# Cross-attention with a second, turned copy of the context: prepared state, norms and squares in one transformer block

## What was changed

The host hands over three more arrays: the context turned (`ctxT`), the state turned (`xT`), and the identity on its own. ScalarE and VectorE make `XT16` from `ctxT`, with the norm weight on the context instead of on the folded matrix; the rows `X` are still loaded, now behind `wv` and `wihT`. The squares of `ctxT` (GpSimd one part, ScalarE two) are summed over partitions by TensorE against a column of ones. The layer norms ahead of the cross-attention and of the self-attention take their sums over partitions from TensorE, on the turned state. The scale of the state is spread by one matmul with the identity, without the diagonal matrix. GpSimd's `low_weights` wait for the end of the softmax, and the self-attention weights' load (`aqk`) for the end of the preparation, whose memory it shares. The layer norm ahead of the experts stays as it was.

```diff
+            sp.dma_start(xT[:], d["xT"]).then_inc(in_xT, 16)
+            sp.dma_start(cols[:], d["cols"]).then_inc(in_cols, 16)
+            sp.dma_start(ident, d["ident"]).then_inc(in_ident, 16)
+            for k, (t0, t1) in enumerate(stretches):
+                m0, m1 = t0 * P, min(t1 * P, M)
+                sp.dma_start(ctxT[:, :, m0:m1], d["ctxT"][:, :, m0:m1]).then_inc(in_XT[k], 16)
+            sp.dma_start(at["wv"], d["wv"]).then_inc(in_wv, 16)
+            sp.dma_start(at["wihT"], d["wihT"]).then_inc(in_wih, 16)
+            for k, (t0, t1) in enumerate(loads):
+                sp.dma_start(X[:, t0:t1, :, 0:P], d["ctx_main"][:, t0:t1]).then_inc(in_X[k], 16)
...
+            sp.dma_start(at["whhT"], d["whhT"]).then_inc(in_whh, 16)
...
+            sp.wait_ge(XT_lo, 3)
+            sp.wait_ge(sq_pool, 1)
+            sp.wait_ge(sq_act, 2)
             sp.dma_start(aqk32[:], d["aqk"]).then_inc(in_aqk, 16)
...
                 if s:
+
+                    pool.wait_ge(a_done, 3 * s + 3)
                     for k in range((s - 1) * C, s * C):
                         low_weights(k)
...
+            def high_context(k):
...
+                for c in range(C):
+                    ins = act.activation(XT16[:, 0, c, t0 * P:t1 * P], ctxT[:, c, t0 * P:t1 * P], ACT.Copy,
+                                         scale=cols[:, C + c:C + c + 1])
+                    ins.then_inc(XT_hi, 1)
...
+            def context_squares(k):
...
+                for t in range(t0, t1):
+                    for c in range(C):
+                        last = pe.matmul(MS[k][:, t:t + 1], sqT[:, c, t * P:(t + 1) * P], ones[:, 0:1],
+                                         start=(t == t0 and c == 0), stop=(t == t1 - 1 and c == C - 1))
+                last.then_inc(ms_sums, 1)
...
-                pe.wait_ge(diag_done, s + 1)
-                pe.matmul(RB, ones[0:N, :], diag[0:N], start=True, stop=True).then_inc(rb_full, 1)
+                pe.wait_ge(hr_ready, s + 1)
+                pe.matmul(RB, hr[0:N].broadcast_to([N, P]), ident[0:N, 0:N], start=True, stop=True).then_inc(rb_full, 1)
...
+                    context_squares(0)
                     spread_scale(s)
-                scores(s, 0)
-                if s == 0:
-                    turn_context(len(pairs) - 1)
+                    first_scores(0)
+                    context_squares(1)
+                    first_scores(1)
+                    first_scores(2)
+                    context_squares(2)
                     fold_values(0)
-                scores(s, 1)
-                if s == 0:
+                    update(s, 0)
                     fold_values(1)
...
+            def column_centre(n, src):
+
+                dve.wait_ge(sums_full, n + 1)
+                link(dve.scalar_tensor_tensor(by_chunk(xc[:]), wide(SUMS), -1.0 / D, by_chunk(src[:]), ALU.mult, ALU.add))
+                dve.scalar_tensor_tensor(xc_sq[:], xc[:], 1.0 / D, xc[:], ALU.mult, ALU.mult).then_inc(xsq_done, 1)
+                dve.wait_ge(var_full, n + 1)
...
+            def low_context(k):
+                t0, t1 = stretches[k]
+                for c in range(C):
+                    dve.wait_ge(XT_hi, C * k + c + 1)
+                    ins = dve.scalar_tensor_tensor(XT16[:, 1, c, t0 * P:t1 * P], ctxT[:, c, t0 * P:t1 * P],
+                                                   cols[:, C + c:C + c + 1], XT16[:, 0, c, t0 * P:t1 * P], ALU.mult,
+                                                   ALU.subtract)
+                ins.then_inc(XT_lo, 1)
...
+                if s + 1 == ITERS:
+                    dve.tensor_tensor(x1T[:], zx[:], mix[:], ALU.add).then_inc(x1T_done, 1)
```

More of the change, by code:

```diff
@@ L52, in perceiver_program @@
     FH = F // C
-    ST = 2
     LATE = 4
@@ L63, in perceiver_program @@
         bank = ctx.enter_context(nc.psum_tensor("bank", [P, 8, 512], F32))
-        const = sb("const", [P, 2 * P + E])
-        ident, avg = (const[:, i * P:(i + 1) * P] for i in range(2))
-        rank = const[:, 2 * P:]
+        ident = sb("ident", [P, P])[:]
+        const = sb("const", [P, P + E])
+        avg = const[:, 0:P]
+        rank = const[:, P:]
         ident16 = sb("ident16", [P, P], F16)
@@ L73, in perceiver_program @@
         x_in = sb("x_in", [P, P])
+        xT = sb("xT", [P, C * N])
+        x1T = sb("x1T", [P, C * N])
+        xc = sb("xc", [P, C * N])
+        xc_sq = sb("xc_sq", [P, C * N])
+        zx = sb("zx", [P, C * N])
+        col_var = sb("col_var", [P, 2])
+        col_root = sb("col_root", [P, 2])
         x1 = sb("x1", [P, P])
@@ L78, in perceiver_program @@
         xn = sb("xn", [P, P])
[L79 to L84, removed]
+        ln_stats = sb("ln_stats", [P, 1, 6])
+        ln_mv = sb("ln_mv", [P, 1, 2])
+        ln_md = sb("ln_md", [P, 1, 2])
+        ln_ve = sb("ln_ve", [P, 1])
+        ln_var = sb("ln_var", [P, 1])
+        ln_r = sb("ln_r", [P, 1])
         GU, DN = 2 * F * C, F // P * D
@@ L212, in perceiver_program @@
         hidT = over(2 * C * P).rearrange("p (k c n) -> p k c n", k=2, c=C)
-        in_x, in_const, in_wqk, in_cols, in_iw, in_wv, in_wih, in_whh = (
-            sem(n) for n in ("in_x", "in_const", "in_wqk", "in_cols", "in_iw", "in_wv", "in_wih", "in_whh"))
+        in_x, in_xT, in_ident, in_const, in_wqk, in_cols, in_wv, in_wih, in_whh = (
+            sem(n) for n in ("in_x", "in_xT", "in_ident", "in_const", "in_wqk", "in_cols", "in_wv", "in_wih", "in_whh"))
+        in_XT = [sem(f"in_XT{k}") for k in range(3)]
         in_X = [sem(f"in_X{k}") for k in range(3)]
@@ L261, in perceiver_program @@
         HMS, RB = bank[0:N, 7, 8:9], bank[:, 7, 64:64 + N]
+        SUMS = bank[:, 5, 0:N]
+        MS = [bank[:, 3 + k, 0:MT] for k in range(3)]
         HT4 = KC // 2
@@ L281, in perceiver_program @@
         parts = ((0, TA // 2), (TA // 2, TA), (TA, MT))
-        EARLY = 3
-        pairs = [(t0, min(t0 + 2, MT)) for t0 in range(0, MT, 2)]
+        stretches = ((0, TA // 2), (TA // 2, TA), (TA, MT))
         loads = ((0, TA // 2), (TA // 2, TA), (TA, MR))
-        XTP = [bank[:, 3 + g % 3, 0:C * (t1 - t0) * P].rearrange("p (c n) -> p c n", c=C)
-               for g, (t0, t1) in enumerate(pairs)]
         block = ctx.enter_context(nc.Block())
@@ L358, in row_norms @@
             def row_norms(k):
-                t0, t1 = halves[k]
+                t0, t1 = stretches[k]
                 pool.wait_ge(ssq_eps, k + 1)
                 pool.tensor_tensor(rinv[:, t0:t1], ms_eps[:, t0:t1], minus_half[:, t0:t1], ALU.pow).then_inc(rinv_ready, 1)
[L364 to L371, removed]
+            column_root(0)
+            t0, t1 = stretches[0]
+            pool.wait_ge(in_XT[0], 16)
+            pool.tensor_tensor(sqT[:, :, t0 * P:t1 * P], ctxT[:, :, t0 * P:t1 * P], ctxT[:, :, t0 * P:t1 * P],
+                               ALU.mult).then_inc(sq_pool, 1)
             for s in range(ITERS):
@@ L375, in _ @@
                 if s == 0:
-                    row_norms(0)
-                    row_norms(1)
+                    for k in range(3):
+                        row_norms(k)
                 t0, t1 = parts[2]
-                pool.wait_ge(rinv_ready, 2)
+                pool.wait_ge(rinv_ready, 3)
                 pool.wait_ge(rb_ready, s + 1)
@@ L394, in _, with square_context, high_fold @@
             act.dma_start(at["wqk"], d["wqk"]).then_inc(in_wqk, 16)
[L395 to L415, removed]
+            def high_context(k):
+                t0, t1 = stretches[k]
+                act.wait_ge(in_XT[k], 16)
+                act.wait_ge(in_cols, 16)
+                if k == 2:
+                    act.wait_ge(pad_clear, 1)
+                for c in range(C):
+                    ins = act.activation(XT16[:, 0, c, t0 * P:t1 * P], ctxT[:, c, t0 * P:t1 * P], ACT.Copy,
+                                         scale=cols[:, C + c:C + c + 1])
+                    ins.then_inc(XT_hi, 1)
+            def square_context(k):
+                t0, t1 = stretches[k]
+                act.activation(sqT[:, :, t0 * P:t1 * P], ctxT[:, :, t0 * P:t1 * P], ACT.Square).then_inc(sq_act, 1)
+            def high_fold(c):
+                act.wait_ge(A_full, c + 1)
+                act.wait_ge(iw_scaled, 1)
+                act.activation(A16[:, 0, c], bank[:, c, 0:D], ACT.Copy, scale=sw_ws[:, c:c + 1]).then_inc(A_hi, 1)
             def high_hh(c):
@@ L448, in _ @@
             for s in range(ITERS):
-                square_state(s)
                 if s == 0:
-                    for g in range(EARLY):
-                        high_context(g)
+                    high_fold(0)
+                    high_context(0)
+                    high_fold(1)
+                    high_context(1)
+                else:
+                    square_state(s)
                 high_query(s)
                 if s == 0:
-                    high_context(EARLY)
-                    act.wait_ge(in_X[1], 16)
-                    square_rows(TA // 2, TA)
+                    square_context(1)
```

(179 more changed lines are left out.)

137 lines of the change are left out of this document (65 added, 72 removed).

## The computation

```python
x = x + cross_attn(layernorm(x), ctx)      # x 64x256, ctx 1601x256 per sample
x = x + attn(layernorm(x))                 # 16 heads, CoPE
x = x + moe(layernorm(x))                  # 8 experts, top 2

def cross_attn(slots, P):                  # P = ctx
    Pn = rmsnorm(P, input_norm_w)
    k, v = Pn @ Wk.T, Pn @ Wv.T
    for _ in range(3):
        q = rmsnorm(slots, slot_norm_w) @ Wq.T
        a = softmax(q @ k.T / 16, axis=-2)             # over the 64 slots
        a = a / (a.sum(-1, keepdims=True) + 1e-6)
        slots = gru_cell(a @ v, slots, ...)            # sigmoid, sigmoid, tanh
    return slots
```

## The kernel as it stood

| | before |
|---|---|
| median of 3 runs | 133.83 us (133.19 to 134.28) |
| profiled execution, its own time | 135.04 us |
| span in the profile, slowest core | 133.2 us (cores 129.0 to 133.2) |
| TensorE matmul busy | 116.5 us, 87% (idle matmuls among them, 32.4) |
| VectorE busy | 75.0 us, 56% |
| ScalarE busy | 50.5 us, 38% |
| GpSimd busy | 23.2 us, 17% |
| HBM read | 21.22 MB |

### Profiler output for the unedited kernel

One profiled execution on the slowest core, in us unless ns is written; L12 is line 12 of the kernel. 1 busy time (PEld: TensorE's weight loads), 2 busy tenths in 40 slices (PEclk: granted clock), 3 DMA queues, 4 the chain that ended last, 5 costly groups with the idle time before them and its releaser, 6 DMA issues.

```text
span 133.2 us, 3212 instructions; the slowest of 8 cores (129.0 to 133.2 us)
## 1 busy us (share of the span) xinstructions
PE 116.5 (87%) x1314; PEld 73.7 (55%) x1314; DVE 75.0 (56%) x246; ACT 50.5 (38%) x153; POOL 23.2 (17%) x32
## 2 busy tenths in 40 slices
PE   6577499998997969979799899995989999999992
PEld 2164387657867836568365379333547332545572
DVE  0135275998757994449944533999853485222310
ACT  3005566559223656336573014344340022222220
POOL 7010354330002722317223100000000100000000
PEclk9967757999999999999999999999999999999999
DMA  2788999999999999300000999999000000000000
GB/s 62 182 204 208 219 258 342 285 327 322 322 360 301 349 314 327 124 0 5 0 5 0 300 275 288 322 299 390 27 0 0 5 0 0 0 0 5 0 0 20
DMA packets 7756, 21.48 MB, mean 161 GB/s; under 512 B 957, under 2 KB 4799, under 8 KB 6335
## 3 DMA queue, kind: packets, MB, share of 16 engines
q1 hardware_dynamic: 7311, 20.63, 50.0%
q10 hardware_dynamic: 432, 0.66, 2.1%
HBM read 21.22 MB, written 0.07 MB: 160 GB/s over the span
## 4 chain that ended last, share of the span: by engine, by line
PE 38%; issue 23%; DVE 18%; DMA 10%; ACT 7%; SPq 1%; POOLq 0%; POOL 0%; DVEq 0%
PE bank L901 10%; DMA arena<-in_ctx_main 10%; PE bank L918 6%; PE bank L582 6%; ACT e L476 4%; PE bank L589 3%; PE bank L645 3%; DVE e L1037 3%; PE bank L909 2%; DVE e L1027 2%; PE bank L728 2%; DVE mx L1032 2%; PE bank L695 1%; DVE e L1058 1%; DVE rr L1018 1%
## 5 line engine op out<-in xcount | busy, mean ns | idle before, releaser
L589 PE MATMUL bank<-idle 128*128 128x512 f16 x121 | 32.4, 402 | 3.4 <-DVE arena L1291 1.7
L589 PEld LDWEIGHTS bank<-idle 128*128 128x128 f16 x121 | 11.6, 105 | 16.3 <-issue 3.3
L728 PE MATMUL bank<-arena,e 128*64 128x129 f32 x156 | 10.6, 278 | 2.9 <-DVE e L1058 2.2
L728 PEld LDWEIGHTS bank<-arena,e 128*64 128x64 f32 x156 | 8.4, 136 | 5.7 <-DVE e L1058 5.7
L355 POOL TENSOR_TENSOR aqk<-aqk 128x1024 f16<-128x1024 f32 x4 | 9.0, 2254 | 11.4 <-ACT aqk L446 11.4
L1365 DVE SCALAR_TENSOR_TENSOR arena<-arena,bank 128x256 f32<-128x256 f32 x8 | 3.4, 419 | 10.7 <-ACT arena L566 10.7
L566 ACT ACTIVATE arena<-bank 128x256 f32<-128x256 f32 x8 | 3.1, 385 | 15.4 <-PE bank L901 15.4
L582 PE MATMUL bank<-q,arena 128*128 128x64 f16 x234 | 7.9, 193 | 0.7 <-ACT q L434 0.7
L645 PE MATMUL bank<-const,arena 128*128 128x128 f32 x26 | 5.8, 371 | 2.8 <-DMA arena<-in_ctx_main 2.8
L348 POOL TENSOR_TENSOR ln_r<-ln_var,minus_half 128x1 f32<-128x1 f32 x3 | 1.7, 559 | 37.4 <-DVE ln_var L960 37.4
L582 PEld LDWEIGHTS bank<-q,arena 128*128 128x128 f16 x234 | 7.2, 98 | 1.3 <-ACT q L434 1.0
(11 more groups left out here) (196 smaller groups left out, 223.1 us busy)
## 6 DMA issues: line engine op xcount, KB each, us to landing
gu_early<-in_gu SPq DMA_DIRECT2D x4, 1024.0 KB, 21.8
aqk<-in_aqk SPq DMA_DIRECT2D x1, 2048.0 KB, 15.7
dn_early<-in_dn SPq DMA_DIRECT2D x4, 512.0 KB, 22.6
aqk<-in_gu SPq DMA_DIRECT2D x2, 1024.0 KB, 9.5
arena<-in_gu SPq DMA_DIRECT2D x2, 1024.0 KB, 12.4
arena<-in_ctx_main SPq DMA_DIRECT2D x3, 512.0 KB, 11.5
av<-in_av SPq DMA_DIRECT2D x1, 1024.0 KB, 18.3
wo<-in_wo SPq DMA_DIRECT2D x1, 1024.0 KB, 19.1
```

Source lines behind the costliest of these rows:

```text
L589: pe.matmul(bank[:, b, :], idle16[:, 0:P], idle16[:], start=True, stop=True)
L728: last = pe.matmul(U[c * N:(c + 1) * N], e32[:, t], X[:, t, c], start=(t == 0), stop=(t == MT - 1))
```

## On the chip

The changed kernel takes 147.0 us (median; 146.3 to 147.6) against 133.5 us for the kernel before on the same chip: ratio 1.10, 95% interval 1.092 to 1.108. All eight cores are slower, 143.2 to 145.6 us where they took 129.0 to 133.2.

What follows compares the result with a forecast made beforehand. Up to the first softmax it took the context's arrival, then its turning on TensorE, as the bound. Gains of 6 + 2 + 0.5 = 8.5 us off 133.8 gave 125.3 us, range 121.8 to 129.3.

Steps and rivals of the forecast that it cites:

- the sums of the context's squares: First softmax: squares wait behind scores on TensorE, their power and product on GpSimd precede its last third; estimated 2 us lost.
- 8 us of gain: Up to the first softmax: with the turns off TensorE, first scores read near 17.5 in place of 25.45, 8 us sooner.
- only move forward with the rest: Experts' loads and the kernel's end: the loads have slack, the end only moves forward; no time of its own given.
- The gain of the preparation: Up to the first softmax: 8 us sooner by taking turns off TensorE, an estimated 2 us given back; net 6 us.
- GpSimd's splitting moved behind the softmax: Iterations 2 and 3: VectorE's subtraction, 1.44 us beside the splitting, had taken 0.41; 1 us less in each, 2 us together.
- the norm on the turned state: Layer norm on the turned state: drops a transpose and some small steps, about 0.5 us less.
- Rows and state weights behind the second copy: Loads: another 1.7 MB is read before the state weights, which land near 26 us, about when needed; both just hide.
- The way to a slower kernel that the forecast named: First update stalls: rows and state weights 10 us later than estimated, TensorE cools waiting; 136 us. Slower by over 1%: 0.03.

## Looking back

### Why the prediction was wrong

The forecast was 125.3 us, faster; the kernel takes 147.0 us, slower.

**The main cause: the squares on TensorE, 8.1 us.** The forecast put the sums of the context's squares at 2 us, GpSimd's steps included, as a short wait behind the scores. In the trace they are 52 fp32 matmuls, each with 128 columns of weights to load for one column of result: 0.21 us each in the changed kernel, 11.1 us in three runs of 3.4, 3.4 and 4.3 us. Nor do they all stand behind the scores: two of the runs come ahead of the scores that are read first, and VectorE waited 5.2 us on core 0 for the second of them before its last subtractions. The third run delayed the last norms and the first update. With 12 matmuls in their place (the sums of each third's first tile used for the whole third, the norms of the other tiles left out) and nothing else changed, the kernel took 134.2 us. With the experts' loads held back in both, 52 or 12 of them made 142.6 or 134.5 us: 8.1 us. The change took 26 turns away from TensorE and put 52 fp32 weight loads there; the forecast made 8 us of gain out of the first and priced the second within its 2 us.

**Their rate is part of their price.** On core 0 the granted clock was 0.51 (1.2 GHz) from 15 to 25 us where it had been 1.00 (2.4 GHz) before. It fell at 15.3 us, in the first squares and behind a wait of 2.0 us for VectorE, and did not rise again until 35.7 us, within a run of 512-column matmuls, though TensorE was busy for 19.6 of the 20.4 us between. 24 score matmuls took 1.4 us there, 20 of the same shape 0.76 us in the next iteration. The Trainium skill, in "TensorE: Matmul & The Clock Gate", section "What's actually happening", says that the slow clock is the default and that activity releases it. The trace agrees in so far as the clock fell behind a wait and rose while TensorE worked; it also shows 20 us of work at 0.50 ahead of that rise. With one matmul on an unused tile behind every second tile of the squares the clock did not rise within them on five of eight cores, and the time was 148.0 us. How the 8.1 us divide between the number of the squares and their rate stays open; cores on which the clock rose among them wrote the first state 3 to 5 us sooner.

**A stop of TensorE for which the forecast had no term: 4.4 us.** The forecast let the end of the kernel "only move forward with the rest". In the self-attention's similarities every core stopped for 2.7 to 4.5 us at one instruction that waits for nothing, and seven of eight recorded half the clock behind it. With the last four experts' loads held back until the values were projected, and TensorE's program as it was, the stop was gone and the time 142.6 us in place of 147.0. The 16 KB instruction packet came at 85 to 86 us in place of 90 to 91: TensorE's code had come late behind the weights. The kernel before had the same loads at the same point, and its packet came as late, 5.0 to 5.9 us after the first projection against 4.9 to 6.3; with 12 matmuls for the squares it came 5.6 to 7.1 us after. Neither stopped. So the loads delay the code in all three, and only in the changed kernel does TensorE run out of code that soon, presumably because its blocks begin elsewhere. "Runtime: NRT & Kernel Launch" of the Trainium skill, section "Instruction fetch mechanics", says that code comes in 16 KiB blocks by DMA while the engine runs the block before, and that this is mostly hidden. The packets are of that size here; hidden they were in the kernel before, and not here.

**The gain of the preparation was sized on the wrong core, and an order on VectorE was left out.** The forecast took 25.45 us as the time of the first scores, from the slowest core of the profile, whose context came late; core 0 read them at 22.87 (median of the cores 22.7). It said 17.5 after the change. The copy itself landed when forecast: its last third at 13.1 to 14.2 us, for a forecast of 13. But even with 12 matmuls for the squares and TensorE at full rate from 19.2 us (more matmuls on the unused tile) core 0 read the first scores at 20.36: VectorE waited 2.6 us for the second run of squares before the last subtractions and the spreading of the norms (2.4 us), which stand ahead of that read. The lead of 2.5 us was then lost: the last third's norms pass TensorE, VectorE, GpSimd and VectorE again, so the last part was read at 25.01 (25.36 before); and the second fold of the value weights, moved between two parts of the update, lengthened the update from 3.8 to 6.0 us. The first state came at 38.70 us, against 37.15 before. Of the 6 us forecast nothing was there.

**Right: GpSimd's splitting moved behind the softmax.** Forecast 1 us in each of two iterations. The subtraction fell from 1.44 to 0.41 us, and iteration 2 from 16.76 to 15.73 us, which is the same 1.03 us; no run took this part of the change alone.

**Wrong in sign: the norm on the turned state, forecast 0.5 us less.** Iteration 3 and the norm behind it took 21.2 us on core 0 with 12 matmuls for the squares, 21.5 before. If the splitting gives 1 us there, as in iteration 2, the norm costs 0.7 us. Two more operations of VectorE, which form the state with its input added, stand in its chain, and on core 7 of the changed kernel the matmul that spreads the scale, ready at 83.15, waits until 83.82 us behind six matmuls on the unused tile.

**Right, but no use: loads.** Rows and state weights behind the second copy were no limit: the state weights landed at 25.3 to 27.6 us, for a forecast of 26, and the first update began at 36.1 us on core 0, where TensorE's own order and VectorE held it. The way to a slower kernel that the forecast named, late loads and a cool TensorE, had the second half right by luck: TensorE did cool, but behind a wait for VectorE.

The account: 133.2 before, 1.3 left with both causes taken away (134.5), 8.1 for the squares, 4.4 for the stop: 147.0. The 4.4 compares two sets of runs beside which the kernel before took 133.5 and 133.2; within the profiles, the time from the first projection to the end fell by 3.85 us when the loads were held back.

### What to carry to other kernels

Price a reduction over partitions by its stationary side: with fp32 data as weights, one column of result cost a whole load of 128 columns here, 0.21 us, and four or five columns cost no more (four such matmuls took 0.86 us). Before a change adds work to an engine, read that engine's order in the stage it enters, and take the start from a typical core, not only from the slowest. And a change of an engine's code can bring a stop far from the edit, where the next block of code comes late behind full DMA queues; look for idle time that nothing released, at the same instruction on all cores.

### What the runs showed of the hardware that was not expected

TensorE can be busy for 20 us and stay at 1.2 GHz: from 15 to 35 us cores 0 and 4 showed granted clocks of 0.51 and 0.52 and a busy share of 96% each.

The granted clock of a stretch ahead of a core's first recorded change reads 1.00 whatever it was: core 7 shows 1.00 from 15 to 25 us, but its 24 score matmuls took 1.46 us, as on core 0, which shows 0.51. The time of a known shape is the safer reading; the Trainium skill, in "TensorE: Matmul & The Clock Gate", section "Seeing it yourself", likewise warns against full trust in single clock records.

A code block that comes late can stop every core alike: 2.7 to 4.5 us in the changed kernel, with the DMA share at 1.02 on core 7. What is late is the packet's start (90.1 us in place of the 86.5 with the loads held back, on core 1), since its transfer takes 0.9 to 2.1 us. The same lateness cost nothing in the kernel before, where the packet started 5.0 to 5.9 us after the first projection and TensorE did not stop.
